# Two load queues, a reordered prelude and a reordered LN3/LN4 border in an 8-core recurrent block and FFN kernel

## The diff under test

WFOLD and the vectors are loaded by ScalarE's queue. In the prelude, LN1's first pair is copied out by VectorE, the conv bias is summed in another PSUM bank, and the first gate comes before the second projection. Weights 2 and 4 are centred while they are split, the other splits and the state chain sit elsewhere in the order, and the border between the FFNs goes tile by tile.

```diff
--- before.py
+++ after.py
@@ -79,6 +79,7 @@
 LN1, LN2, LN3, LN4 = range(4)
 NUPDATE = 4
 COPIED = (3, 2, 4, 5)
+CENTRED_LATE = (2, 4)
 CHAIN = (5, 0, 6, 0, 0, 0)
 WARM_UP = 20
 
@@ -251,7 +252,7 @@
 
                 return BB[:, :, t * P:(t + 1) * P]
             if r == LN1 and t >= TPP:
-                bank = (flat(XA[:]), flat(XB[:]))[t % TPP]
+                bank = A[t % TPP]
             else:
                 bank = T[:, t % TPP]
             return bank[:, 0:D].rearrange("p (c t) -> p c t", c=KC)
@@ -308,8 +309,6 @@
                 sy.dma_start(X[:, TPP * j:TPP * (j + 1)], x_d[:, TPP * j:TPP * (j + 1)]).then_inc(ld_x[j], 16)
 
             pair(0)
-            sy.dma_start(vec[:], vec_d).then_inc(ld["vec"], 16)
-            sy.dma_start(WFOLD[:], wfold_d).then_inc(ld["fold"], 16)
             pair(1)
             sy.dma_start(WGATE[:], wgate_d).then_inc(ld["gate"], 16)
             sy.dma_start(WP1[:], wp1_d).then_inc(ld["p1"], 16)
@@ -378,10 +377,10 @@
                         if c == KC - 1:
                             ins.then_inc(lora_mm, 1)
 
-            def turn_norm(r, j):
+            def turn_norm(r, j, some=range(TPP)):
 
                 into_h = r in (LN2, LN4)
-                for t in tiles(j):
+                for t in (TPP * j + i for i in some):
                     pe.wait_ge(ln_norm, NT * r + t + 1)
                     if r == LN2 and t >= TPP:
                         pe.wait_ge(n_hi, NT * LN2 + KC)
@@ -416,7 +415,7 @@
                 pe.wait_ge(ld["vec"], 16)
                 for m in range(KC):
                     for k in range(KC):
-                        ins = pe.matmul(B[1][:, m:m + 1], WFOLD[:, 1, k, m * P:(m + 1) * P], col(V_BP2, k),
+                        ins = pe.matmul(XB[:, 0, m:m + 1], WFOLD[:, 1, k, m * P:(m + 1) * P], col(V_BP2, k),
                                         start=(k == 0), stop=(k == KC - 1))
                 ins.then_inc(bconv_mm, 1)
 
@@ -424,7 +423,6 @@
 
                 if j == 0:
                     pe.wait_ge(conv_copied, 1)
-                    pe.wait_ge(bconv_done, 1)
                 pe.wait_ge(n_hi, TPP * (j + 1))
                 linear_features(lambda m: (B, A)[j][m][:, 0:PT], WC, H[j], cv_mm)
 
@@ -438,7 +436,6 @@
             def gate_a(j):
                 if j == 0:
                     pe.wait_ge(ld["gate"], 16)
-                    pe.wait_ge(n_hi, NT)
                 for c in range(KC):
                     pe.wait_ge(x2_done[c], j + 1)
                 linear_features(lambda m: (XA, XB)[j][:, m, :], WGATE[:, 0], G[j]).then_inc(ra_mm, 1)
@@ -624,20 +621,18 @@
                 pe.wait_ge(id_zero, 3)
                 pe.matmul(B[1][0:2 * LOW_ROW, 0:D], ones[:], st_out[:], start=True, stop=True).then_inc(lrow_mm, 1)
 
-            def lru(j):
-                if j == 0:
+            def lru(t):
+                if t == 0:
                     pe.wait_ge(lru_done, 1)
-                for i, t in enumerate(tiles(j)):
-                    if j == 0:
-                        pe.wait_ge(ff_norm, NT * (NBLK - 1) + TPP + i + 1)
-                    else:
-                        pe.wait_ge(x_done, NT + t + 1)
-                    pe.wait_ge(n_hi, NT * LN3 + t + 1)
-                    for k in range(KC):
-                        pe.matmul(lru_bank(t), H[j][:, k, i * P:(i + 1) * P], WD[:, k, :], start=(k == 0), stop=False)
+                if t < TPP:
+                    pe.wait_ge(ff_norm, NT * (NBLK - 1) + TPP + t + 1)
+                else:
+                    pe.wait_ge(x_done, NT + t + 1)
+                pe.wait_ge(n_hi, NT * LN3 + t + 1)
+                for k in range(KC):
+                    pe.matmul(lru_bank(t), H[t // TPP][:, k, t % TPP * P:(t % TPP + 1) * P], WD[:, k, :], start=(k == 0), stop=False)
                 pe.wait_ge(lrow_ready, 1)
-                for t in tiles(j):
-                    add_row(lru_bank(t), R_LRU, first=False, last=True).then_inc(l_mm, 1)
+                add_row(lru_bank(t), R_LRU, first=False, last=True).then_inc(l_mm, 1)
 
 
             pe.wait_ge(warm_set, 1)
@@ -650,8 +645,8 @@
             fold_conv_bias()
             project2(0)
             turn_norm(LN1, 1)
+            gate_a(0)
             project2(1)
-            gate_a(0)
             gate_x(0)
             gate_a(1)
             gate_x(1)
@@ -674,7 +669,10 @@
                         fft(use, NBLK - 1, 1)
                 for i in range(TPP):
                     ffb_tokens_begin(use, 1, i)
-                ffb_tokens_end(use, 1, range(TPP))
+                ffb_tokens_end(use, 1, (0,))
+                if use == 0:
+                    turn_norm(LN3, 0, (0,))
+                ffb_tokens_end(use, 1, (1,))
 
             def feed_forward(use):
                 ffa(use, 0, 0)
@@ -691,10 +689,12 @@
 
             feed_forward(0)
             state_row()
-            turn_norm(LN3, 0)
-            lru(0)
+            turn_norm(LN3, 0, (1,))
+            for t in tiles(0):
+                lru(t)
             turn_norm(LN3, 1)
-            lru(1)
+            for t in tiles(1):
+                lru(t)
             turn_norm(LN4, 0)
             feed_forward(1)
 
@@ -702,6 +702,8 @@
         @block.scalar
         def _(act):
 
+            act.dma_start(WFOLD[:], wfold_d).then_inc(ld["fold"], 16)
+            act.dma_start(vec[:], vec_d).then_inc(ld["vec"], 16)
             act.wait_ge(ld["vec"], 16)
             act.activation(sp[:, 0], vec[:, V_LAM * KC:(V_LAM + 1) * KC], ACT.Abs).then_inc(lam_abs, 1)
             act.wait_ge(lam_abs, 1)
@@ -773,6 +775,11 @@
 
             def weight_high(i):
                 act.wait_ge(wf_done, i + 1)
+                if i in CENTRED_LATE:
+                    for c in range(KC):
+                        ins = act.activation(W[:, i, 0, c], WF[i][:, c], ACT.Identity, bias=wsum[:, i, c:c + 1])
+                    ins.then_inc(wf_hi, 1)
+                    return
                 high(W_FF0 + i, WF[i][:], wf_hi)
 
             def ff_squares(use, b, j):
@@ -809,7 +816,6 @@
 
             act.wait_ge(fold_mm, KC)
             act.activation(WC[:], flat3(B[0]), ACT.Identity).then_inc(conv_copied, 1)
-            norm_copy(LN1, 0)
             norm_copy(LN1, 1)
             conv_out(0)
             conv_out(1)
@@ -836,7 +842,7 @@
             ln_squares(LN2, 1)
             act.wait_ge(bias_sum, 1)
 
-            def ffn_layers(use, beside):
+            def ffn_layers(use):
                 for b in range(NBLK):
                     for j in range(NPAIR):
                         ff_squares(use, b, j)
@@ -847,6 +853,8 @@
                             for c in range(KC):
                                 h_start_high(LN2, 1, c)
                         else:
+                            if use == 0 and NPAIR * b + j < NLIN - 2:
+                                weight_high(NPAIR * b + j + 2)
                             if use == 0 and b and j == 0:
                                 h_high(use, b - 1, 1)
                             elif use == 0 and b < NBLK - 1 and j == 1:
@@ -854,25 +862,22 @@
                             ff_norms(use, b, j)
                         if use == 0 and (b, j) == (NBLK - 1, 1):
                             ln_squares(LN3, 0, (0,))
-                        if (use, b, j) == (0, NBLK - 1, 0):
-                            weight_high(1)
                         ff_gelu(use, b, j)
-                        beside(b, j)
-
-            def weights_beside(b, j):
-                if b < 2:
-                    weight_high((NPAIR * b + j + 3) % NLIN)
-
-            ffn_layers(0, weights_beside)
+
+            ffn_layers(0)
             ln_squares(LN3, 0, (1,))
-            norm_copy(LN3, 0)
+            norm_copy(LN3, 0, (0,))
             ln_squares(LN3, 1)
+            norm_copy(LN3, 0, (1,))
+            weight_high(0)
+            ln_squares(LN4, 0, (0,))
             norm_copy(LN3, 1)
-            ln_squares(LN4, 0)
+            ln_squares(LN4, 0, (1,))
+            weight_high(1)
             for c in range(KC):
                 h_start_high(LN4, 0, c)
             ln_squares(LN4, 1)
-            ffn_layers(1, lambda b, j: None)
+            ffn_layers(1)
 
 
         @block.gpsimd
@@ -1177,6 +1182,9 @@
                     if c < KC - 1:
                         step(ins)
                 then(ins)
+                if i:
+                    dve.tensor_scalar(wsum[:, i], wsum[:, i], -1.0 / D, None, ALU.mult).then_inc(wf_done, 1)
+                    return
                 then(dve.tensor_scalar(wsum[:, i], wsum[:, i], -1.0 / D, None, ALU.mult))
                 for c in range(KC):
                     ins = dve.tensor_scalar(w[:, c], w[:, c], wsum[:, i, c:c + 1], None, ALU.add)
@@ -1186,6 +1194,12 @@
 
             def weight_low(i):
                 dve.wait_ge(wf_hi, parts_of_weight(i))
+                if i in CENTRED_LATE:
+                    for c in range(KC):
```

(46 more changed lines are left out.)

## The program it belongs to

```python
x = x + recurrent(layernorm(x))   # x1 = gelu(x Wp1+bp1); x2 = relu(conv_w (x Wp2+bp2) + conv_b)
                                  # r,i = sigmoid(gates of x2); a = exp(-8 softplus(-Lam) r)
                                  # h = a h + sqrt(1-a*a)(i x2), a scan over tokens; out = (x1 h) Wp3 + bp3
x = x + ffn(layernorm(x))         # 3 blocks: h = h + linear(gelu(layernorm(linear(h)))), weights dequantised + LoRA
x = x + lru(layernorm(x))         # y = 2 Re(C (Lambda x0 + gamma B u)) + D u
x = x + ffn(layernorm(x))         # the same weights again
```

## Where the time went without the edit

| what | us |
|---|---|
| median of 2 runs (111.39 to 111.41) | 111.4 |
| the profiled execution's own time | 111.67 |
| its span, slowest core (108.7 to 109.6 over the cores) | 109.6 |
| TensorE busy (matmuls) | 101.2, 92% |
| VectorE busy | 79.5, 73% |
| ScalarE busy | 67.4, 62% |
| GpSimd busy | 44.5, 41% |

### Its profile

How to read it: one execution, slowest core, us unless ns; L and a number is a source line. 1 busy time by engine, 2 the same in 40 slices (tenths; PEclk the granted TensorE clock), 3 DMA queues, 4 the chain that set the end, 5 groups by cost and what they waited for, 6 DMA issues and landing times.

```text
span 109.6 us, 1984 instructions; the slowest of 8 cores (108.7 to 109.6 us)
## 1 busy us (share of the span) xinstructions
PE 101.2 (92%) x634; PEld 86.9 (79%) x634; DVE 79.5 (73%) x279; ACT 67.4 (62%) x175; POOL 44.5 (41%) x113
## 2 busy tenths in 40 slices
PE   6977889999999999997999998999989999999890
PEld 6976868888787778886887887957768999999790
DVE  0386659588888699999996865966567778778351
ACT  4100332879972557976798998345498788787700
POOL 6533047878887534050322515013351440442200
PEclk9999999999999999999999999999999999999999
DMA  2899999899700000000000000000000000000112
GB/s 86 98 318 329 305 253 334 266 343 356 247 7 0 0 0 9 0 3 0 0 0 0 6 0 0 0 0 0 0 0 6 0 0 0 0 3 6 48 48 96
DMA packets 3998, 8.68 MB, mean 79 GB/s; under 512 B 586, under 2 KB 1108, under 8 KB 3732
## 3 DMA queue, kind: packets, MB, share of 16 engines
q1 hardware_dynamic: 3988, 8.56, 25.7%
HBM read 8.03 MB, written 0.52 MB: 78 GB/s over the span
## 4 chain that ended last, share of the span: by engine, by line
PE 60%; ACT 10%; POOL 8%; DVE 8%; DMA 6%; issue 2%; SPq 1%; POOLq 0%; DVEq 0%
DMA WFOLD<-w_fold 6%; PE XA L615 6%; POOL rstd L912 6%; PE A L346 5%; PE T L544 4%; PE A L358 4%; PE BB L569 3%; PE A L464 3%; PE T L346 3%; POOL rstd L906 3%; PE BB L573 3%; ACT NRM L792 2%; PE A L361 2%; ACT SQ L784 2%; ACT G L807 2%
## 5 line engine op out<-in xcount | busy, mean ns | idle before, releaser
L912 POOL TENSOR_TENSOR rstd<-ss,mhalf 128x1 f32<-128x1 f32 x24 | 15.5, 657 | 31.2 <-ACT SQ L784 31.1
L906 POOL TENSOR_TENSOR rstd<-ve,mhalf 128x1 f32<-128x1 f32 x16 | 8.6, 550 | 17.8 <-ACT NRM L719 12.9
L807 ACT ACTIVATE G<-T,vec,gam 128x256 f32<-128x256 f32 x24 | 12.2, 560 | 3.8 <-PE T L544 3.8
L544 PE MATMUL T<-ident,NRM 128*128 128x128 f32 x48 | 9.4, 294 | 1.1 <-ACT NRM L792 0.7
L1012 DVE CAST GH<-G 128x256 fp32r<-128x256 f32 x20 | 5.8, 293 | 5.3 <-ACT G L807 5.1
L719 ACT ACTIVATE NRM<-X,sbias 128x256 f32<-128x256 f32 x12 | 6.0, 504 | 4.6 <-DVE sbias L1025 4.6
L544 PEld LDWEIGHTS T<-ident,NRM 128*128 128x128 f32 x48 | 5.1, 140 | 4.2 <-ACT NRM L792 3.6
L358 PE MATMUL A<-W,HH 128*128 128x256 f32 x40 | 7.1, 295 | 0.8 <-DVE HH L1292 0.8
L569 PE MATMUL BB<-GH,W 128*128 128x256 f32 x48 | 7.7, 282 | 0.0
L645 PE MATMUL T<-SQ 128*128 128x128 f32 x40 | 6.6, 344 | 1.0 <-DVE SQ L1304 1.0
L1015 DVE TENSOR_TENSOR GL<-G,GH 128x256 fp32r<-128x256 f32 x20 | 7.5, 419 | 0.0
(11 more groups left out here) (260 smaller groups left out, 288.6 us busy)
## 6 DMA issues: line engine op xcount, KB each, us to landing
QI<-q SPq DMA_DIRECT2D x6, 256.0 KB, 14.4
WF<-scales SPq DMA_DIRECT2D x6, 256.0 KB, 14.5
BN<-lru_b SPq DMA_DIRECT2D x1, 1024.0 KB, 11.6
CT<-lru_c SPq DMA_DIRECT2D x1, 1024.0 KB, 14.3
X<-x SPq DMA_DIRECT2D x2, 256.0 KB, 5.2
WFOLD<-w_fold SPq DMA_DIRECT2D x1, 512.0 KB, 7.1
WGATE<-w_gates SPq DMA_DIRECT2D x1, 512.0 KB, 8.2
WP<-w_p SPq DMA_DIRECT2D x2, 256.0 KB, 8.6
```

The costliest lines, as they stand in the source:

```text
L544: ins = pe.transpose(T[:, c, (t % TPP) * P:(t % TPP + 1) * P], NRM[:, t, c * P:(c + 1) * P], ident[:])
L807: act.activation(G[j][:, c], T[:, c, 0:PT], ACT.Gelu, scale=gam[:, b, c:c + 1], bias=col(V_BET + b, c)).then_inc(g_done, 1)
L906: pool.tensor_tensor(rstd[:, t:t + 1], ve[:, t:t + 1], mhalf[:], ALU.pow).then_inc(ln_rstd, 1)
L912: pool.tensor_tensor(rstd[:, t:t + 1], ss[:, t:t + 1], mhalf[:], ALU.pow).then_inc(ff_rstd, 1)
```

## A guess before measuring

The prediction took TensorE to bound the kernel almost everywhere and counted only its waits: start 0, first FFN layers 0.8, NRM 0.4, border 1.3, in sum 2.5 us, from 111.4 to 108.9 us, range 107.3 to 110.8.

## On the chip

Change in run time: +5.3%.

| | before | after |
|---|---|---|
| median, us | 111.56 (10 runs) | 117.6 (11 runs) |
| ratio after/before, 95% interval | | 1.0527 [1.0494, 1.0560] |
| the profiled execution's own time, us | 111.67 | 116.7 |
| its span, slowest core, us | 109.6 | 114.9 |
| the vectors are there (VectorE's first use), mean of the 8 cores, us | 4.66 | 8.63 |

The kernel became slower by 5.3%, some 5.9 us. The forecast was 108.9 us. The page after has the whole loss in the first eleven slices; a slice is now 2.87 us.

A forecast was written before the change was run, and what follows sets the result against it.

The forecast's parts named there:

- WFOLD lands 0.5 to 1.3 us earlier: Start: TensorE's wait of 1.1 us for WFOLD, landing at 8.75 us, shrinks as its load leaves x's queue for ScalarE's.
- If the vectors land near 7.5 us, the statistics begin near 9.2, and the first projection is no earlier than before; start in sum 0, give or take 1 us: Start: vectors queue behind WFOLD's 512 KB, statistics follow 1.75 us after them; gains and losses cancel, 0 within 1 us.
- The 0.8 us wait for HH in the first FFN layers vanishes: First FFN layers: two centring passes and four state chain links leave VectorE ahead of HH; 0.8 us saved.
- 0.4 us from the waits for NRM: ScalarE splits weights while GpSimd computes rstd, not after the GELU; perhaps 0.4 of 0.7 us waiting for NRM saved.
- 1.3 us at the border between the FFNs: Border: earlier LN3 turn, tile-by-tile LRU updates and weight splits filling waits; 1.3 us saved over both pairs.
- The compute part: First FFN layers, NRM waits and border together: 0.8 + 0.4 + 1.3 = 2.5 us saved.
- The stated way to a slower end: Vectors after 9 us, statistics near 11, start loses 3 us, weight splits delay border: 113.8 us; slower by over 2%: 0.06.

## Looking back

### Why the prediction was wrong

**The main cause.** WFOLD's 512 KB were put on a second queue, beside x and the vectors instead of behind them. Moving WFOLD and the vectors alone, with all compute as before, made the kernel 5.5% slower (117.55 against 111.5 us). With all of the change but these two loads it took 110.86 us, 0.6% faster than before. With only the vectors put back on SyncE's queue it still took 116.76 us, 4.5% slower. The x tiles and vectors that start the kernel then share the transfer with WFOLD. On the mean of the cores x's first pair, issued first and at 0.73 us in both kernels, took 6.5 us to land instead of 3.5, and VectorE had the vectors at 8.63 us instead of 4.66. WFOLD itself, the load that was to gain, let its matmuls start at 8.06 us instead of 8.16. This early transfer is slow before as after: the first two slices of the page before moved 86 and 98 GB/s, about 0.5 MB in 5.5 us, and the later ones some 320 GB/s. What stands first in those 5.5 us is what the start is made of. By the Trainium skill, page "DMA: Bandwidth & Descriptors", section "Issuing engines are not separate DMA queues", loads from both engines end up on the same 16 DMA engines and interleave, and a second issuer saves only issue time. The traces agree: WFOLD was issued 0.9 us earlier and landed 0.6 us earlier, at 7.5 instead of 8.1 us on the mean, and x and the vectors paid for it.

**"WFOLD lands 0.5 to 1.3 us earlier."** Right as it stands, at the lower end: 0.6 us on the mean of the cores. But its matmuls started only 0.1 us earlier, as TensorE was still in its warm-up matmuls on five of the eight cores when WFOLD was there. The step asked neither what else TensorE was doing nor what the other loads would lose.

**"If the vectors land near 7.5 us, the statistics begin near 9.2, and the first projection is no earlier than before; start in sum 0, give or take 1 us."** This is the step that failed: the start was put at 0 and cost 6.6 us on core 0. The 1.75 us from the vectors to the statistics held (9.37 to 11.12 us). But the chain was not carried on: 2.24 us more to LN1's transposition on TensorE and 2.53 to the first projection, which began at 15.89 us instead of 11.89. Even core 1, which had the vectors at 7.39 us, began its projection at 13.92 us, and before at 11.72. So the start without the clock was worth about +2 us for a landing at 7.5 us, not 0. And the vectors were later than that, 8.63 us on the mean.

**The clock was left out.** On core 0 TensorE had nothing to do for 3 us, and was then granted 0.50; the first projection took 3.75 us instead of 1.97. Core 1, with the vectors 2 us earlier and no wait over 1.6 us, fell to 0.50 too and kept it until 22 us, and its span was 114.7 us, hardly less than core 0's 114.9. Matmuls whose results nobody uses, put into the hole, brought 1.5 us back (ratio 1.0391 against 1.0527), although three cores still lost the clock. The last gate started 6.6 us late on core 0.

**"The 0.8 us wait for HH in the first FFN layers vanishes."** Right: it is gone from the waits, and with the loads put back, but all of the reordered compute kept, the second run of FFN products with the whole weight (`BB<-G,WF`) started 1.1 us earlier on core 0 than before.

**"0.4 us from the waits for NRM."** Not shown: between those products and the LRU's state row another 0.25 us came, but the waits for NRM themselves still add to 0.7 us.

**"1.3 us at the border between the FFNs."** Missed. With the loads put back, the lead over the kernel before was 1.4 us at the state row, on entering the border, and 1.4 us at LN4's transposition. ScalarE took LN4's squares before the copy of LN3's second pair, and TensorE waited 0.76 us for that copy. The splits of weights moved in there also lie among these steps; what they cost apart was not tried.

**The sum.** The compute part was forecast at 2.5 us and gave 0.6 (of core 0's lead of 1.4 us at LN4, 0.3 went in a new wait for a norm behind it and 0.4 in the last stores); the loads were forecast at 0 and cost 6.5 us (1.0527 against 0.9942). The stated way to a slower end, late vectors and a start that loses 3 us, and 113.8 us, had the right mechanism at half the size and no clock in it; it should have carried far more weight than 0.06.

**What is open.** The order in which the two queues are served is not settled. With WFOLD first on ScalarE's queue, x's first pair is late wherever it stands in SyncE's (it is there at 6.90 us when it stands in front and at 7.29 us behind the vectors), and the vectors are late behind x (7.82 us) and early ahead of it (4.48 us). That fits queues that take turns in large shares. By the Trainium skill, page "DMA: Bandwidth & Descriptors", section "Queues, rings and completion order", each DMA engine goes round the queues by whole packets of some 9 to 17 descriptors. The page after counts 288 packets for WFOLD and the vectors on 16 engines, 9 for each load and engine; if these are the skill's descriptors, all of WFOLD's share on an engine would be one turn. That is an inference and no run isolates it. With the vectors first on ScalarE's queue and WFOLD behind them, x's first pair landed as early as before on five cores, 3.1 to 3.6 us from its issue, but three got the vectors only at 7.1 to 7.2 us and x as late, and the kernel took 113.8 us; the cause of that is open. Nor was it tried to let ScalarE issue WFOLD only when x's first pair and the vectors have landed.

### What to carry to other kernels

Here a second queue added no transfer rate at the start of the kernel (the first two slices moved 86 and 98 GB/s before, 11 and 173 after); it took away the order. Keep the small loads that everything waits for ahead of a large one in the same queue, and before moving a load ask which others it will now run beside. When a load gets later, follow its consumer to the end of the chain, engine by engine, and reckon with the half clock if TensorE will stand idle.

### What the runs showed of the hardware that was not expected

- A load of 24 KB took 8.2 us to land behind WFOLD's 512 KB in one queue and beside x in the other, 7.7 us behind x and beside WFOLD, and 3.3 us with only 256 KB of x ahead of it and WFOLD behind it.
- An idle stretch of TensorE of 3 us was followed by a granted clock of 0.50 until the end of a projection that took 3.75 us. The same came on a core whose longest wait was 1.6 us. With the long hole filled, three of eight cores still had 0.50 for half of 13.3 to 20.0 us.
- In one execution the same load was there at 4.0 us on one core and at 7.2 us on another, and the slowest core sets the time: spans of 107.7 and 113.2 us stood side by side.
